# Block attention with sixteen row buffers and loads three groups ahead, MLP rows fetched two ahead, and waits carried by instructions

## What was changed

There are three parts. (1) In block attention there are 16 row tiles instead of 12, the last four lying where the folds' operands (`tq`) were staged; the load of a group is issued three groups ahead instead of two, and that of group 2 right at the start. (2) In the MLP the load of a row is a plan step of its own, two rows ahead of the row's use, and the preparation of a group begins 300 cost units later. (3) Throughout, the last wait before an instruction is carried by this instruction instead of standing before it.

```diff
@@ plan_block
-            if g + 2 < NG:
-                add("load", g + 2)
+            if g + 3 < NG:
+                add("load", g + 3)
...
         add("load", 1)
         fold("qk", 1)
+        add("load", 2)
         add("wv", 1)
@@ plan_mlp
+        rows = [(gi, i) for gi, gr in enumerate(groups) for i in range(len(gr))]
         def prep(gi):
+            if gi > 0:
+                yield 300
             for i in range(len(groups[gi])):
                 add("row", gi, i)
                 yield 600
+                if 4 * gi + i + 2 < len(rows):
+                    add("fetch", *rows[4 * gi + i + 2])
...
+        add("fetch", *rows[0])
+        add("fetch", *rows[1])
         side = prep(0)
@@ BlockMem
         self.x = [sb(f"p_x{i}", [128, D]) for i in range(12)]
+        self.x += [k.w1a[:, i * 2048:(i + 1) * 2048].bitcast(F32) for i in range(4)]
@@ sync_block
         if name == "load":
             for j in GROUPS[a[0]]:
-                if j >= 12:
-                    e.wait_ge(*K.g_out(j - 12))
-                    if j - 12 >= OWN_B:
-                        e.wait_ge(*K.st[j % 4]("x1", j - 12))
-                e.dma_start(out=B.x[j % 12][:], in_=K.xin[j * 128:(j + 1) * 128, :]).then_inc(
-                    *K.ld[j % 12].up("x", j, by=16))
+                if 12 <= j < 16:
+                    e.wait_ge(*K.t_fold("vo", 1, 1, 3))
+                if j >= 16:
+                    e.wait_ge(*K.g_out(j - 16))
+                    if j - 16 >= OWN_B:
+                        e.wait_ge(*K.st[j % 4]("x1", j - 16))
+                e.dma_start(out=B.x[j % 16][:], in_=K.xin[j * 128:(j + 1) * 128, :]).then_inc(
+                    *K.ld[j % 16].up("x", j, by=16))
@@ sync_mlp
-        if name == "row":
+        if name == "fetch":
@@ tensor_block, one of the carried waits; the same in all functions of the five stages
-            e.wait_ge(*yp_free[nh])
             for dc in range(8):
                 m = e.matmul(B.YP[nh][:, :], sap(B.uT, dc * 512 + i * 128, [[1, 128]]),
                              sap(B.wvo, dc * 1024 + nh * 512, [[1, 512]]), start=dc == 0, stop=dc == 7)
+                if dc == 0:
+                    m._wait_ge(*yp_free[nh])
```

More of the change, by code:

```diff
@@ L567, in signals @@
         self.c = row("const", 5)
-        self.ld = row("loaded", 12)
+        self.ld = row("loaded", 16)
         self.tb = row("table", 8)
@@ L716, in sync_block @@
                 e.wait_ge(*K.v_y(j, 1))
-                e.dma_start(out=K.x1sp[r:r + 128, :], in_=B.x[j % 12][:]).then_inc(
+                e.dma_start(out=K.x1sp[r:r + 128, :], in_=B.x[j % 16][:]).then_inc(
                     *K.st[j % 4].up("x1", j, by=16))
@@ L744, in tensor_block @@
             e.wait_ge(*K.g_row("x", j))
-            if tb_free:
-                e.wait_ge(*tb_free)
             for c in range(8):
                 m = e.transpose(B.TB[:, c * 128:(c + 1) * 128], B.xh[j % 8][:, c * 128:(c + 1) * 128], K.ident[:])
+                if c == 0 and tb_free:
+                    m._wait_ge(*tb_free)
             m.then_inc(*K.t_x.up("x", j))
@@ L762, in tensor_block @@
                              start=hc == 0, stop=hc == 7)
+                if hc == 0 and yp_free[dc % 2]:
+                    m._wait_ge(*yp_free[dc % 2])
             m.then_inc(*K.t_fold.up(kind, half, nh, dc))
@@ L779, in tensor_block @@
                              sap(B.xhT[g % 2], dc * 512, [[1, n * 128]]), start=dc == 0, stop=dc == 7)
+                if dc == 0 and ec >= 2:
+                    m._wait_ge(*K.a_q(g, ec - 2))
+                elif dc == 0 and g > 0:
+                    m._wait_ge(*K.a_q(g - 1, ec + 6))
             m.then_inc(*K.t_q.up(g, ec))
@@ L790, in tensor_block @@
                 for ec in range(8):
-                    e.matmul(o, sap(B.qT, ec * 512 + i * 128, [[1, 128]]),
-                             sap(B.xhT[g % 2], ec * 512 + i * 128, [[1, 128]]), start=ec == 0, stop=False)
+                    m = e.matmul(o, sap(B.qT, ec * 512 + i * 128, [[1, 128]]),
+                                 sap(B.xhT[g % 2], ec * 512 + i * 128, [[1, 128]]), start=ec == 0, stop=False)
+                    if i == 0 and ec == 0:
+                        m._wait_ge(*K.a_q(g, 7))
                 m = e.matmul(o, K.ident[:], B.mcaus[:], start=False, stop=True)
@@ L797, in tensor_block @@
             e.wait_ge(*K.a_exp(g))
-            e.wait_ge(*tb_free)
             for i in range(len(GROUPS[g])):
                 m = e.transpose(B.TB[:, i * 128:(i + 1) * 128], B.pb[:, i * 128:(i + 1) * 128], K.ident[:])
+                if i == 0:
+                    m._wait_ge(*tb_free)
             m.then_inc(*K.t_p.up(g))
@@ L814, in tensor_block @@
                              B.pT[:, i * 128:(i + 1) * 128], start=True, stop=True)
+                if i == 0 and dc >= 2:
+                    m._wait_ge(*evac(g, dc - 2))
+                elif i == 0 and g > 0:
+                    m._wait_ge(*evac(g - 1, dc + 6))
             m.then_inc(*K.t_u.up(g, dc))
@@ L837, in vector_stats @@
     e.bn_stats(st[:, o + 6:o + 12], x[:, 512:1024]).then_inc(*K.v_bn.up(*key))
-    e.wait_ge(*K.v_bn(*key))
-    e.bn_aggr(mv[:, 2 * i:2 * i + 2], st[:, o:o + 12]).then_inc(*K.v_stat.up(*key))
+    e.bn_aggr(mv[:, 2 * i:2 * i + 2], st[:, o:o + 12])._wait_ge(*K.v_bn(*key)).then_inc(*K.v_stat.up(*key))
 def vector_block(K, e, plan):
@@ L852, in vector_block @@
                 e.wait_ge(*K.g_row("x", GROUPS[g - 2][-1]))
-            e.wait_ge(*K.ld[j % 12]("x", j))
-            vector_stats(K, e, B.x[j % 12], B.st, seen, B.mv[g % 2], i, ("x", j))
+            e.wait_ge(*K.ld[j % 16]("x", j))
+            vector_stats(K, e, B.x[j % 16], B.st, seen, B.mv[g % 2], i, ("x", j))
             seen += 1
@@ L881, in vector_block @@
                 e.wait_ge(*K.a_exp(g - 1))
-            e.wait_ge(*K.t_s(g))
             e.tensor_reduce(B.mx[:, 0:n], B.SC[:, 0:n * 128].rearrange("p (g w) -> p g w", g=n), AX.X, ALU.max,
[L884 to L888, removed]
+                            negate=True)._wait_ge(*K.t_s(g)).then_inc(*K.v_max.up(g))
+            e.tensor_scalar(dn[:, 4:4 + n], dn[:, 0:n], 1e-6, None, ALU.add)._wait_ge(*K.a_exp(g)).then_inc(*K.v_dn.up(g))
+            e.reciprocal(dn[:, 4:4 + n], dn[:, 4:4 + n])._wait_ge(*K.v_dn(g)).then_inc(*K.v_den.up(g))
         elif name == "pt":
@@ L893, in vector_block @@
                 e.wait_ge(*K.t_u(g - 1, 7))
-            e.wait_ge(*K.t_p(g))
-            e.tensor_copy(B.pT[:, 0:w], B.TB[:, 0:w]).then_inc(*K.v_tb.up("p", g))
+            e.tensor_copy(B.pT[:, 0:w], B.TB[:, 0:w])._wait_ge(*K.t_p(g)).then_inc(*K.v_tb.up("p", g))
         elif name == "u" and a[1] % 2 == 1:
@@ L905, in vector_block @@
             j = GROUPS[g][i]
-            o = B.x[j % 12][:, nh * 512:(nh + 1) * 512]
+            o = B.x[j % 16][:, nh * 512:(nh + 1) * 512]
             if i == 0 and nh == 0:
@@ L918, in vector_block @@
             e.wait_ge(*K.v_y(j, 1))
-            vector_stats(K, e, B.x[j % 12], B.st, seen, B.mv[2 + g % 2], i, ("y", j))
+            vector_stats(K, e, B.x[j % 16], B.st, seen, B.mv[2 + g % 2], i, ("y", j))
             seen += 1
@@ L943, in scalar_block @@
                 e.wait_ge(*K.t_s(g - 1))
[L944 to L945 removed]
+            e.copy(sap(B.qT, ec * 512, [[1, w]]), B.QP[ec % 2][:, 0:w])._wait_ge(*K.t_q(g, ec)).then_inc(*K.a_q.up(g, ec))
         elif name == "score":
@@ L956, in scalar_block @@
                                  bias=B.mx[:, i:i + 1], accum_out=B.den[g % 2][:, i:i + 1])
+                if i == 0:
+                    m._wait_ge(*K.v_max(g))
             m.then_inc(*K.a_exp.up(g))
@@ L1022, in gpsimd_block @@
                         e.wait_ge(*K.sg[3]("xf"))
-                e.tensor_scalar(f[:], B.x[j % 12][:], B.nm[k][:, i:i + 1], B.rs[k][:, i:i + 1], ALU.add,
+                e.tensor_scalar(f[:], B.x[j % 16][:], B.nm[k][:, i:i + 1], B.rs[k][:, i:i + 1], ALU.add,
                                 ALU.mult).then_inc(*K.g_out.up(j))
@@ L1161, in tensor_attn @@
                              A.wqkv[:, kc * 1536 + s * 512:kc * 1536 + s * 512 + 512], start=kc == 0, stop=kc == 7)
+                if kc == 0 and pr_free[z]:
+                    m._wait_ge(*pr_free[z])
             if half == 1:
@@ L1185, in tensor_attn @@
                                  start=kb == tl[0][0], stop=kb == tl[-1][0], tile_position=(64 * h, 0))
+                    if kb == tl[0][0] and h == 0 and sc_free[at]:
+                        m._wait_ge(*sc_free[at])
             m.then_inc(*K.t_sc.up(*((li, g, hp, u) if (hp, u) != (3, len(banks) - 1) else (li, g, 3))))
@@ L1203, in tensor_attn @@
                         e.wait_ge(*K.v_ones(li))
-            if q == 0 and av_free:
-                e.wait_ge(*av_free)
             k0 = max(q - 4, key_min(g, b_lo))
@@ L1212, in tensor_attn @@
                              start=kb == k0, stop=kb == q)
+                if kb == k0 and q == 0 and av_free:
+                    m._wait_ge(*av_free)
             if q == n - 1:
```

(58 more changed lines are left out.)

104 lines of the change are left out of this document (28 added, 76 removed).

## The computation

```python
# x: (4, 8192, 1024) float32
x = x + attn(layernorm(x))      # causal softmax attention inside blocks of 128 rows, one head of 1024
x = x + ffn(layernorm(x))       # two layers of the following
def _layer(x, ...):
    qkv = shift_token(x) @ wqkv                 # 8 heads of 64, l2norm, rotary
    o = local_attention(q, k, v)                # a query sees the 512 keys before it
    x = x + o @ wo
    h = shift_token(x)
    h = layernorm(h) * lg + lb
    a, g = jnp.split(h @ w1 + b1, 2, axis=-1)   # 1024 -> 2 * 2730
    return x + (a * gelu(g)) @ w2 + b2          # 2730 -> 1024
```

## The kernel as it stood

| | |
|---|---|
| time, median of 3 runs | 3693.0 us (3689.38 to 3704.2) |
| the profiled execution's own time | 3698.18 us |
| its span on the slowest core | 3696.6 us (cores: 3656.1 to 3696.6) |
| busy: PE, DVE, ACT, POOL | 85%, 40%, 23%, 30% |
| chain that ended last: PE, DMA, DVE, issue | 65%, 10%, 8%, 5% |
| DMA issue of rows, `p_x<-xin` | x39, 512.0 KB each, 11.7 us to landing |

### One profiled run, no edit

How to read it: one execution, slowest core, us unless ns; L and a number is a source line. 1 busy time by engine, 2 the same in 40 slices (tenths; PEclk the granted TensorE clock), 3 DMA queues, 4 the chain that set the end, 5 groups by cost and what they waited for, 6 DMA issues and landing times.

```text
span 3696.6 us, 52812 instructions; the slowest of 8 cores (3656.1 to 3696.6 us)
## 1 busy us (share of the span) xinstructions
PE 3155.2 (85%) x18121; PEld 1520.1 (41%) x18442; DVE 1486.4 (40%) x2715; ACT 864.3 (23%) x1324; POOL 1095.4 (30%) x988
## 2 busy tenths in 40 slices
PE   6867776678874999999999968888489999999999
PEld 3433342234432444444444533444244444444446
DVE  2354444567853223222222217888332223222221
ACT  1211111445650111111111114666210111111111
POOL 4244454444411221212222105444022221212212
PEclk9988998889986999999999989999699999999999
DMA  9656668896747242444324234666642211222112
GB/s 169 143 136 160 169 154 171 103 171 150 184 144 245 68 90 67 112 101 88 78 72 100 69 105 91 160 155 179 195 156 86 80 63 61 77 86 69 69 40 80
DMA packets 343635, 433.92 MB, mean 117 GB/s; under 512 B 208850, under 2 KB 243922, under 8 KB 342354
## 3 DMA queue, kind: packets, MB, share of 16 engines
q1 hardware_dynamic: 291138, 327.23, 31.7%
q0 software_dynamic: 38736, 70.27, 12.7%
q10 hardware_dynamic: 13504, 33.03, 2.7%
HBM read 303.30 MB, written 173.02 MB: 129 GB/s over the span
## 4 chain that ended last, share of the span: by engine, by line
PE 65%; DMA 10%; DVE 8%; issue 5%; SPq 4%; ACT 3%; ACTq 2%; POOL 2%; POOLq 0%; DVEq 0%; another core or an unknown queue 0%
PE m_pu L1498 32%; PE m_pd L1512 18%; PE a_pr L1160 6%; DMA p_x<-xin 3%; PE p_yp L827 3%; PE a_pr L1226 2%; PE a_av L1209 2%; ACT a_pT L1360 1%; ACTq L1603 1%; DMA m_xa<-xasp 1%; PE a_sc L1182 1%; DMA m_xa<-xbsp 1%; DMA xfb<-p_xf 1%; DMA swo<-fwo 1%; DVE a_pT L1285 1%
## 5 line engine op out<-in xcount | busy, mean ns | idle before, releaser
L1498 PE MATMUL m_pu<-wA,m_w1b 128*128 128x512 bf16 (+3 forms) x4668 | 976.0, 367 | 4.4
L1498 PEld LDWEIGHTS m_pu<-wA,m_w1b 128*128 128x128 bf16 x4752 | 462.6, 98 | 491.7
L1617 ACT ACTIVATE wA<-m_pu,m_b1c 128x512 bf16<-128x512 f32 (+3 forms) x378 | 250.7, 664 | 1668.2 <-PE m_pu L1498 1665.2
L1160 PE MATMUL a_pr<-wA,a_xT 128*128 128x512 bf16 x1663 | 433.0, 400 | 86.6 <-DMA a_xT<-xlb 29.8
L1512 PE MATMUL m_pd<-m_w,m_h 128*128 128x512 bf16 x2150 | 497.2, 379 | 3.1
L1570 DVE SCALAR_TENSOR_TENSOR m_h<-m_pu,m_b1c,wA 128x512 bf16<-128x512 f32 (+3 forms) x288 | 206.3, 721 | 611.2 <-ACT wA L1617 610.5
L1360 ACT ACTIVATE a_pT<-a_sc,a_nb 128x1024 bf16<-128x1024 f32 (+1 forms) x344 | 362.8, 1103 | 179.1 <-PE a_sc L1182 177.2
L1498 PE MATMUL m_pu<-wA,w1a 128*128 128x512 bf16 (+3 forms) x1417 | 317.0, 383 | 51.0 <-DVE m_h L1570 47.6
L1512 PEld LDWEIGHTS m_pd<-m_w,m_h 128*128 128x128 bf16 x2208 | 213.2, 98 | 243.6
L1285 DVE TENSOR_TENSOR a_pT<-a_pT,a_mul 128x256 bf16<-128x256 bf16 (+1 forms) x476 | 250.0, 562 | 131.7 <-ACT a_pT L1360 130.5
L1581 DVE TENSOR_TENSOR m_xr<-m_pd,m_xr 128x512 f32<-128x512 f32 x138 | 95.5, 692 | 491.8 <-PE m_pd L1512 491.8
(11 more groups left out here) (109 smaller groups left out, 2897.9 us busy)
## 6 DMA issues: line engine op xcount, KB each, us to landing
p_x<-xin SPq DMA_DIRECT2D x39, 512.0 KB, 11.7
xfsp<-p_xf SPq DMA_DIRECT2D x39, 512.0 KB, 3.8
a_xr<-xfsp SPq DMA_DIRECT2D x35, 512.0 KB, 5.5
xasp<-a_xr SPq DMA_DIRECT2D x35, 512.0 KB, 3.7
m_xr<-xasp SPq DMA_DIRECT2D x35, 512.0 KB, 6.0
xlsp<-m_xr SPq DMA_DIRECT2D x35, 512.0 KB, 3.0
a_xr<-xlsp SPq DMA_DIRECT2D x35, 512.0 KB, 5.5
xbsp<-a_xr SPq DMA_DIRECT2D x35, 512.0 KB, 3.7
```

Source lines behind the costliest of these rows:

```text
L1160: m = e.matmul(Z[:, :], T[:, kc * 128:(kc + 1) * 128], A.wqkv[:, kc * 1536 + s * 512:kc * 1536 + s * 512 + 512], start=kc == 0, stop=kc == 7)
L1498: m = e.matmul(M.PU[at][:, lo:w], M.w1_cols(kc, pr * 256 + part * 128), M.hT[gi % 2][:, kc * 512 + lo:kc * 512 + w], start=kc == 0, stop=k ...
L1617: e.activation(ge[:, lo:w], M.PU[at + 1][:, lo:w], AF.Gelu, bias=M.b1c[:, 2 * pr + 1:2 * pr + 2]).then_inc(*K.a_g.up(li, gi, pr))
```

## Measured

Run time went down by 3.0%.

The changed kernel takes 0.9695 of the time of the kernel before, 95% interval 0.968 to 0.9711. From 3693.0 us that is 3580 us, 113 us less. The profiled execution took 3582.32 us, its slowest core 3580.8 us.

The account below looks back on a forecast made before the run. The prediction took TensorE to bound most of the span, with block attention a chain held by late loads. It summed 3693 - 60 - 42 - 15 + 5 = 3581 us, within 3535 to 3630.

Parts of the forecast that it names:

- The late loads stop VectorE, and through it TensorE: Block attention and MLPs: VectorE stands for late row loads, so TensorE waits, 57.8 us and 47.6 us in all.
- Block attention: 60 us, less 5 us at the start: Block attention: 16 buffers and earlier loads gain 60 of 75 us of waits and slow matmuls; 5 us charged against it.
- The start: 5 us for the folds' weights: Kernel start: loading group 2 early adds 2 MB, delaying the folds' weights by up to 13 us, 5 charged.
- The MLPs: 42 us: MLPs: fetching rows two ahead hides VectorE's load waits, gaining 42 of TensorE's 47.6 us in 16 waits.
- Carried waits: 15 us, in the local attentions: Local attentions: carried waits save hundredths of a microsecond per hop, 15 us in all, the least certain term.
- The slower side: Whole kernel: DMA bandwidth bounds loads, stalls move, folds lose 13 us, carried waits cost TensorE; near 3725 us, slower 0.02.

## Afterwards

### Why the prediction was right in sum and wrong in its terms

The main cause of the 113 us is that rows are now there when VectorE reaches them, in block attention and in the MLPs; the shorter hops between engines come second. Putting in the MLP's earlier row fetch alone brought some 52 us (3639 and 3643 us), block attention's earlier loads alone 23 us (ratio 0.9937), the carried waits alone 46 us (ratio 0.9875). The forecast was 3581 us, and the ratio 0.9695 gives 3580 us. This closeness is luck: the forecast had given these three parts 42, 55 and 15 us, so that one was far too high and two were too low, and the misses cancelled.

*The late loads stop VectorE, and through it TensorE.* This held in both places. VectorE's wait for block attention's rows fell from 158.3 to 17.3 us, TensorE's wait for the MLP's gate products `m_h` from 47.6 to 4.5 us.

*Block attention: 60 us, less 5 us at the start.* Mis-sized; the stage became 38 us shorter with the whole change, and 20 us with the earlier loads alone. The prediction counted 75 us in stalls and slow matmuls behind them and kept 60 of these, "as the next waits (VectorE's transposed copies, GpSimd's tail) take some back". The wait that came next was one that it didn't name. With the rows early, GpSimd gets to its four bias additions earlier, and they now run while VectorE adds 1e-6 to the softmax sums. This add of 128x4 numbers rose from 0.48 to 5.37 us in the median, and TensorE still waited 39.5 of the former 57.8 us. Without the add the changed kernel took 3536 us, and block attention ended 88 us before that of the kernel before (14 us of which the carried waits brought when alone), so the expected gain was there and the collision took 50 us of it back. With GpSimd's bias addition cut to 8 columns the add took 0.17 us, and TensorE no longer waited for the row tiles `p_x`. In the kernel before, leaving the add out changed nothing (ratio 1.0007). What the early trace allowed was to ask what GpSimd would be doing beside VectorE once the rows came early; the prediction asked this only of the DMA queues.

The Trainium skill, page SBUF — State Buffer, section Who interferes with whom, says that a `tensor_scalar` can run in a mode using both port pairs, that one pair is shared with GpSimd, and that whoever comes second is blocked for the whole instruction. The trace agrees on who is held: the `tensor_scalar` is, while the reciprocal took 0.18 us beside the same bias additions, and VectorE's evictions out of PSUM started beside them too. On how long, the measurement goes further: one bias addition takes 2.35 us, but the add that was held for 5.25 us was held over the ends of two of them (the second and third of four), until the last of the row had ended. Nor did coming first protect it: once the add started 0.35 us before a bias addition, while GpSimd was issuing a DMA, and it still ended 0.04 us after this addition.

*The start: 5 us for the folds' weights.* This held. The folds began 3.2 us later (38.0 instead of 34.8 us, DMA share 1.03) and ended 5.0 us later (116.0 instead of 111.0 us), and the first out-projection began 4.1 us later, before and after:

```profile
135.39 3.40 PE L827 MATMUL p_yp<-p_wvo,p_uT 128*128 128x512 bf16 x15
```

```profile
139.53 3.62 PE L840 MATMUL p_yp<-p_wvo,p_uT 128*128 128x512 bf16 x16
```

The next run of them began at 146.8 instead of 146.6 us, after a wait of 3.6 instead of 7.8 us, so by then the delay was made up.

*The MLPs: 42 us, "it can't give much more, as only 31 us of each MLP are idle".* Mis-sized; they became 59 us shorter between the two profiled executions (54.5 us with the fetch alone), and the times with the fetch alone give 52 us. Some of the 59 us may be chance, as the second MLP took 1033 us instead of 1042 in a kernel that had left it as it was. But the idle time isn't the whole price of a stall. Two groups of the first MLP in the kernel before, after a wait of TensorE of 2.65 and of 2.49 us, by the chain of waits (start, us, what):

```profile
1397.30 7.89 PE m_pu L1498 x28
...
1515.66 6.20 PE m_pu L1498 x28
```

The same stretches by the windows view (us, busy and instructions of each engine, then PEclk, DMA share, GB/s):

```profile
1397.30:1405.20 7.90, 7.89 (x28) 3.23 (x30) 1.26 (x2) 0.69 (x1) 1.76 (x3) 0.78 0.55 134
1515.66:1521.86 6.20, 6.20 (x28) 2.83 (x30) 1.26 (x2) 0.69 (x1) 1.78 (x3) 1.00 0.54 128
```

The same 28 matmuls take 7.89 us at a mean granted clock of 0.78 behind one stall, and 6.20 us at 1.00 behind another. Slow matmuls count as busy, so they don't show as idle. The prediction had added this term in block attention and left it out here. After the change each full group takes 114.02 us, where in the first MLP it took 116.5 to 118.5 us.

*Carried waits: 15 us, in the local attentions.* Mis-sized: alone they brought 46 us, three times as much. The place was right but not the only one. With them alone, 18 us came from the local attentions and 14 us from block attention, which is also a chain of hops. In the chain that ended last of that kernel the steps fell from 4920 to 3629, and the share of "issue" from 5.3% to 3.4% of the span. In the first MLP a full group stayed at 116.2 us or more with the carried waits alone.

*The slower side*, that the loads are bound by bandwidth so that the stalls only move, is refuted: VectorE's wait for them is 17.3 us, at 166 GB/s in the stage against 155 GB/s. That carried waits would cost TensorE time is refuted too, by the 46 us that they brought alone.

### What to carry to other kernels

When a load is moved earlier, all that hangs on it moves too: lay the timelines of VectorE and GpSimd side by side for the new order, and look for tiny VectorE instructions on the critical path that would fall beside a row of long GpSimd ones. An instruction on 4 numbers per partition that takes microseconds, where it took 0.17 us alone, is being held, and its end, matched with the ends on the other engine, names the holder. When sizing a stall of TensorE, add the slow matmuls behind it: the busy column hides them.

### What the runs showed of the hardware

- A `tensor_scalar` of 128x4 fp32 from SBUF to SBUF took 0.17 us alone, 0.34 to 0.48 us beside GpSimd's scalings in the kernel before, and in the changed kernel 0.54 to 7.4 us beside its bias additions, depending on how much of their row (the additions that GpSimd runs one behind the other) was left. It ended within 0.04 us of the end of the row, over the boundaries between the additions. That was so with a separate wait instruction before each bias addition (earlier loads alone, 243.26 + 4.32 against 238.30 + 9.25 us) as well as without.
- A break in the row lets it in. In the kernel before, GpSimd issued a DMA between two bias additions near the start of block attention: the one ended at 85.75 us, the add at 85.78 us (0.33 us long), and the next began at 86.37 us.
- Coming first is not enough. In the changed kernel the first of these adds started at 89.21 us, while GpSimd issued a DMA (88.90 to 89.54 us). The bias addition that began behind it at 89.56 us went ahead and ended at 91.92 us, the add at 91.96 us.
- Beside the scalings it came through at the end of the first (309.29 + 1.19 = 310.48 us against 310.02 + 0.48 = 310.50 us). Why a row of one kind lets it in between and a row of the other doesn't was not tried.
- A reciprocal of the same size and place isn't held by the bias additions: 0.18 us.
- TensorE's granted clock fell just behind a stall of 2.65 us: at 1398.2 to 1401.2 us of the kernel before it was at 0.50 (1.2 GHz), and the stall had ended at 1397.3 us. Behind one of 2.49 us it stayed at 1.00; that the length of the stall decides this isn't shown.
- Taking 39.5 us of waits out of block attention shortened it by 50 us; a mean granted clock of 0.93 instead of 0.90 goes with it.
